# Projections in column tiles of 32, in a re-planned order of steps, in a two-block attention kernel

**Profiler page.** One profiled execution on the slowest core, in us unless ns is written; L12 is line 12 of the kernel. 1 busy time (PEld: TensorE's weight loads), 2 busy tenths in 40 slices (PEclk: granted clock), 3 DMA queues, 4 the chain that ended last, 5 costly groups with the idle time before them and its releaser, 6 DMA issues.

```text
span 980.1 us, 17755 instructions
## 1 busy us (share of the span) xinstructions
PE 787.8 (80%) x6664; PEld 439.5 (45%) x6664; DVE 585.1 (60%) x1223; ACT 527.7 (54%) x1068; POOL 261.9 (27%) x292
## 2 busy tenths in 40 slices
PE   3068888888758888988888888888888998888896
PEld 2034444444323332454544454545455665555464
DVE  5245665666537776557574747474726657666772
ACT  2015555655435565556666575757575655444554
POOL 4033445554313330112121211212222331111111
PEclk9556999999879997879999999999999999898999
DMA  2523323332241312111020202120142323333400
GB/s 69 117 79 84 99 70 108 113 100 72 69 115 38 101 52 72 31 31 52 12 68 6 53 29 52 31 52 1 50 119 72 109 68 99 103 105 113 116 29 15
DMA packets 65741, 67.97 MB, mean 69 GB/s; under 512 B 16084, under 2 KB 59736, under 8 KB 63928
## 3 DMA queue, kind: packets, MB, share of 16 engines
q1 hardware_dynamic: 65128, 66.53, 24.7%
q10 hardware_dynamic: 528, 0.31, 0.1%
HBM read 46.61 MB, written 19.78 MB: 68 GB/s over the span
## 4 chain that ended last, share of the span: by engine, by line
PE 62%; DVE 16%; issue 9%; ACT 5%; DMA 4%; POOL 2%; SPq 1%; POOLq 0%; DVEq 0%; ACTq 0%
PE o_bank L871 14%; PE mx_bank L817 10%; DVE neg_max L1110 10%; PE st_bank L846 8%; PE misc L757 8%; PE misc L654 4%; ACT probs L1034 3%; PE misc L661 3%; PE misc L680 3%; PE misc L765 3%; PE misc L712 3%; DVE rest L1086 3%; DMA qc_rows<-mT 2%; PE misc L734 2%; PE misc L647 2%
## 5 line engine op out<-in xcount | busy, mean ns | idle before, releaser
L1110 DVE TENSOR_REDUCE neg_max<-mx_bank 128x1 f32<-128x512 f32 (+3 forms) x640 | 411.4, 682 | 295.4 <-PE mx_bank L817 293.9
L1034 ACT ACTIVATE probs<-st_bank 128x512 f32<-128x512 f32 (+1 forms) x672 | 360.7, 573 | 259.8 <-PE st_bank L846 259.0
L817 PE MATMUL mx_bank<-k_rows,q_rows 48*128 48x256 bf16 (+2 forms) x768 | 183.4, 360 | 65.2 <-DVE neg_max L1110 51.7
L871 PE MATMUL o_bank<-probs,v_rows 128*32 128x256 f32 (+2 forms) x2688 | 186.6, 394 | 3.0 <-ACT probs L1034 2.1
L846 PE MATMUL st_bank<-q_rows,k_rows 50*128 50x256 bf16 (+1 forms) x1216 | 150.6, 282 | 17.2 <-ACT probs L1034 15.2
L817 PEld LDWEIGHTS mx_bank<-k_rows,q_rows 48*128 48x128 bf16 (+1 forms) x768 | 49.7, 98 | 156.0 <-DVE neg_max L1110 99.6
L871 PEld LDWEIGHTS o_bank<-probs,v_rows 128*32 128x32 f32 (+1 forms) x2688 | 78.0, 113 | 66.4 <-issue 33.5
L846 PEld LDWEIGHTS st_bank<-q_rows,k_rows 50*128 50x128 bf16 (+1 forms) x1216 | 60.2, 98 | 105.6 <-issue 54.5
L757 PE MATMUL misc<-hT,w_ff 128*128 128x256 f32 x320 | 77.1, 388 | 4.9 <-ACT hT L927 4.2
L757 PEld LDWEIGHTS misc<-hT,w_ff 128*128 128x128 f32 x320 | 58.3, 190 | 18.2 <-ACT hT L927 6.0
L1247 POOL CAST qk_parts<-rest 128x512 bf16<-128x512 f32 (+2 forms) x24 | 12.9, 536 | 179.0 <-DVE rest L1086 179.0
(11 more groups left out here) (129 smaller groups left out, 964.2 us busy)
## 6 DMA issues: line engine op xcount, KB each, us to landing
ctx_scr<-ff_buf SPq DMA_DIRECT2D x16, 384.0 KB, 2.6
k_rows<-ctx_scr SPq DMA_DIRECT2D x16, 240.0 KB
k_rows<-ctx_scr SPq DMA_DIRECT2D x24, 160.0 KB
kc_rows<-xT_scr SPq DMA_DIRECT2D x48, 80.0 KB
k_rows<-ctx_scr SPq DMA_DIRECT2D x8, 480.0 KB
qk_parts<-cakv_scr SPq DMA_DIRECT2D x8, 480.0 KB, 4.0
qk_scr<-qk_parts SPq DMA_DIRECT2D x16, 192.0 KB, 2.2
k_rows<-ctx_scr SPq DMA_DIRECT2D x8, 320.0 KB
```

The lines of the kernel that those rows point to most:

```text
L817: last = nc.tensor.matmul(mx_bank[no % MX_BANKS][0:n_q, r * f.nk:(r + 1) * f.nk], q_of(f, b)[row:row + f.rows, slot, q0:q0 + n_q], k_of(f, ...
L871: last = nc.tensor.matmul(o_bank[HW * k:HW * (k + 1), half_of * f.nq:(half_of + 1) * f.nq], v_tile(f, b, kt, ks, GH * g + k), probs[0:ks, ...
L1034: nc.scalar.activation(probs[:, u % P_RING, k, 0:2 * f.nq], bank[:, 0:2 * f.nq], ACT.Exp, scale=f.scale).then_inc(exp_done, 1)
L1110: nc.vector.tensor_reduce(neg_max[c % 2][0:f.n_q, col:col + f.per_bank], mx_bank[no % MX_BANKS][0:f.n_q, 0:f.per_bank * f.nk].rearrange("p ...
```

**Old kernel.**

| what | before |
|---|---|
| time, median of 3 runs | 978.66 us (974.56 to 981.21) |
| the profiled execution: its time, its span | 981.94 us, 980.1 us |
| TensorE matmul busy, instructions | 787.8 us (80%), 6664 |
| TensorE weight load busy | 439.5 us (45%) |
| matmuls of the eleven groups of projections that the change touches (added up) | 265.8 us busy, 1136 instructions |
| VectorE busy | 585.1 us (60%) |
| ScalarE busy | 527.7 us (54%) |
| GpSimd busy | 261.9 us (27%) |
| chain that ended last | PE 62%, DVE 16%, issue 9%, ACT 5%, DMA 4% |
| TensorE busy in 0-25, 25-50, 50-75, 75-100 us | 8.24, 0.00, 17.99, 21.54 us |
| granted clock in the same four | 0.90, 0.50, 0.57, 0.67 |
| TensorE busy, granted clock in 100-250, 250-400 us | 128.41 us, 0.98; 115.42 us, 0.86 |
| the same in 400-550, 550-700, 700-850 us | 131.05, 0.95; 129.85, 1.00; 130.30, 0.98 |

**Reference program.**

```python
# block 0, 20 heads of 8
h1 = _ln(x, n1_g, n1_b)
x = _attn(h1, h1, q1, k1, v1, o1_w, o1_b, heads) + x          # self
h2 = _ln(x, n2_g, n2_b)
x = _attn(h2, context, q2, k2, v2, o2_w, o2_b, heads) + x     # cross
h3 = _ln(x, n3_g, n3_b)
proj = h3 @ ff_w1 + ff_b1                                     # 160 x 1280
a, g = jnp.split(proj, 2, axis=-1)
x = a * jax.nn.gelu(g, approximate=False) @ ff_w2 + ff_b2 + x
# block 1, 8 heads of 20; enc = ctx[:, :508], ca = ctx[:, 508:]
hs = _mha(x @ Wq, enc @ Wk, enc @ Wv)                         # text
ca_q1 = jnp.einsum('btc,th->bch', ca, Wq_ca)
ca_hs1 = _mha(ca_q1, x, x)                                    # cam, 96 queries
ca_hs2 = _mha(ca_hs1 @ Wq, ca @ Wk_ca, ca @ Wv_ca)
out = (hs + spread(ca_hs2)) @ Wout + b_out + x
```

**Change tried.** The change has two parts. First, a function `project` issues a projection as several matmuls of 32 stationary columns each (the last may be narrower), each into its own 32 partitions of the bank, with the same moving operand; it is used for the q, k, v, output and context projections, the feed-forward and the last projection. Transposes, `camq`, `cakv` and `cam2q` stay as they are. Second, the plan is another: the places of the steps come from a table `AT`; the chunks' `MX` steps are placed back from their deadlines; a pass `settled` moves steps of ScalarE and VectorE that empty `misc` banks ahead of steps that wait for later work of TensorE; the sequences 0 and 1 and the context of sequence 0 are prepared earlier; the clearing of buffers is in another order and covers fewer partitions for the context; the late weights are loaded in two parts with the feed-forward's apart; and the `bias` steps of GpSimd, which wait for the late weights, come after the first slots (`b + 2`) rather than before the layernorm of sequence 1.

The diff, cut to its core:

```diff
-CLEARED = ("hT0", "qk", "v1", "hT1", "q2", "Wq", "kctx", "hT2", "ctxT", "cakv", "v2", "Wv", "oT0", "oT1", "o1", "o2", "Wout", "ff1")
-CLEARED_AT = {"hT0": -60, "qk": -60, "v1": -60, "hT1": -46, "q2": -45, "Wq": -44.8, "kctx": -44.6}
+
+CLOSE = 0.8
...
+    "rows_self": 37,
+    "rows_self_by": 1.2,
+    "self": 54.8,
+    "context": 10,
+    "kctx": 12.5,
+    "kctx_by": 2.8,
+    "camq": 2.3,
+    "cakv": 5.5,
+    "rows_cross": 56,
+    "rows_cross0": 39,
+    "rows_cross_by": 2,
...
+CLEARED = ("hT0", "qk", "v1", "kctx", "cakv", "ctxT0", "hT1", "q2", "Wq", "o1", "o2", "Wout", "ff1", "ctxT1", "v2", "Wv", "hT2", "ctxT2", "oT0", "oT1")
+CLEARED_AT = dict(zip(CLEARED, (-60, -60, -60, -44, -43.9, -43.8, -43.7, -43.6, -43.5, -43.4, -43.3, -43.2, -34.9, -31, -30.9, -30.8, -30.7, -30.6, -25, -24.9)))
...
-            self.before_self(b, 20 * b - 48.8)
-            self.context(b, 20 * b + 10)
+            self.before_self(b, 20 * b - AT["self"] if b > 1 else (-40, -30.2)[b])
+            self.context(b, 20 * b - AT["context"] if b else -33)
             self.after_self(b, 20 * (b + 1))
             self.after_cross(b, self.first_slot["cross", b] + CROSS.slots)
             self.last_blocks(b, self.first_slot["cam", b])
-        self.dve.append((-43.5, ("ident_bf",)))
+        self.dve.append((-21, ("ident_bf",)))
+        self.act.append((-34, ("lay", "ctx")))
+        self.act.append((-22, ("lay", "late")))
         for i, name in enumerate(CLEARED):
-            self.dve.append((CLEARED_AT.get(name, -39.5 + 0.7 * i), ("clear", name)))
-        self.sp.append((-33, ("weights",)))
+            self.dve.append((CLEARED_AT[name], ("clear", name)))
+        self.sp.append((-39, ("weights", 0)))
+        self.sp.append((-12, ("weights", 1)))
         for i in range(2):
-            self.dve.append((-49 + 10 * i, ("vones", i)))
+            self.dve.append(((-38, -34.8)[i], ("vones", i)))
         for i in range(ROWS_RING):
-            self.pool.append((-60 + 12 * i, ("kones", i)))
+            self.pool.append(((-60, -42, -18)[i], ("kones", i)))
         for i in range(2):
             self.pool.append((-2 + i, ("kones", ROWS_RING + i)))
             self.pool.append((self.first_slot["cross", B - 2 + i] + CROSS.slots + 7, ("vtext", i)))
         for engine in (self.pe, self.act, self.dve, self.pool, self.sp):
             engine.sort(key=lambda step: step[0])
             engine[:] = [step for _, step in engine]
+        for engine, empties in ((self.act, "A"), (self.dve, "D")):
+            engine[:] = self.settled(engine, empties)
...
+    def settled(self, engine, empties):
+
+
+        at = {step: i for i, step in enumerate(self.pe)}
+        banked = [s for s in self.pe if s[0] in EMPTIED_BY and not (s[0] == "ff2" and s[2] == 0)]
+        again = {s: at[banked[m + MISC_BANKS]] if m + MISC_BANKS < len(banked) else len(at) for m, s in enumerate(banked)}
+        due = [s for s in engine if s[0] in ("hi", "rest") or s in again]
+        due.sort(key=lambda s: again[self.made_by(s)])
+        done, order = set(), []
+        for step in engine:
+            seen = at.get(self.made_by(step), -1)
+            while due and again[self.made_by(due[0])] <= seen:
+                first = due.pop(0)
+                if first not in done:
+                    done.add(first)
+                    order.append(first)
+            if step not in done:
+                done.add(step)
+                order.append(step)
+        return order
...
+        ends, steps, latest = {}, {}, None
+        for c in reversed(range(len(self.chunks))):
+            f, b, groups = self.chunks[c]
+            end = self.first_slot[f.name, b] + GH * f.pairs * groups[0] - LEAD
+            ends[c] = end if latest is None else min(end, latest)
+            steps[c] = 1 if ends[c] == end else CLOSE
+            latest = ends[c] - steps[c] * f.fills * len(groups)
         for c, (f, b, groups) in enumerate(self.chunks):
-            begin = self.first_slot[f.name, b] + GH * f.pairs * groups[0]
-            parts = [key for key in self.fills if key[0] == c]
-            end = begin - LEAD
-            since = end - len(parts) if until is None else until
+            end, parts = ends[c], [key for key in self.fills if key[0] == c]
+            since = end - steps[c] * len(parts)
             for j, key in enumerate(parts):
-                at = since + (j - j % f.tiles + 0.5) * (end - since) / len(parts)
+                at = since + steps[c] * (j - j % f.tiles) + AT["mx"]
                 self.pe.append((at, ("MX", *key)))
-                self.dve.append((at + 1 + 0.3 * (j % f.tiles), ("MX", *key)))
-            self.dve.append((end + 1.6, ("NM", c)))
-            self.pe.append((end + 2.5, ("MT", c)))
-            self.act.append((end + 3.5, ("MT", c)))
-            self.sp.append((end + 4, ("MD", c)))
-            until = end
+                self.dve.append((at + AT["mx_read"] + 0.3 * (j % f.tiles), ("MX", *key)))
...
-        self.pool.append((at + 10.5, ("bias", k, b)))
+        self.pool.append((max(at + AT["bias"], b + 2), ("bias", k, b)))
...
-                    sp.wait_ge(cleared, len(CLEARED))
...
+                    if args[0] == 0:
+                        sp.wait_ge(cleared, CLEARED_NO["Wout"])
+                        for n, src in (("o1", "o1_b"), ("o2", "o2_b"), ("ff2", "ff_b2"), ("out", "b_out")):
+                            sp.dma_start(biases[n][:, :], w[src].rearrange("(o n) -> o n", o=1).broadcast_to([128, D])).then_inc(w_rest, 16)
+                        for n in ("v2", "Wv"):
+                            sp.dma_start(thin[n][0:CD, :], w[n]).then_inc(w_rest, 16)
+                        for n in ("o1", "o2", "Wout"):
+                            sp.dma_start(wide[n][0:HALF, :, :], w[n].rearrange("(c p) n -> p c n", c=2)).then_inc(w_rest, 16)
+                    else:
+                        sp.wait_ge(cleared, CLEARED_NO["ff1"])
+                        sp.dma_start(w_ff1[0:HALF, :, :], w["ff_w1"].rearrange("(c p) n -> p c n", c=2)).then_inc(w_rest, 16)
+                        sp.dma_start(w_ff2[:, :, :], w["ff_w2"].rearrange("(j p) n -> p j n", p=128)).then_inc(w_rest, 16)
+                        sp.dma_start(pick[:, :], w["pick"]).then_inc(w_rest, 16)
...
+            def project(to, weight, rhs, start, stop):
+
+                for j in range(0, weight.shape[1], 32):
+                    last = nc.tensor.matmul(to[j:min(j + 32, weight.shape[1]), :], weight[:, j:min(j + 32, weight.shape[1])], rhs, start=start, stop=stop)
+                return last
...
             def project_tok(bank, lhs, weight):
                 for t in range(TT):
                     for c in range(2):
-                        last = nc.tensor.matmul(bank[:, t * D:(t + 1) * D], lhs[:, c, t * 128:(t + 1) * 128],
-                                                weight[:, c, :], start=(c == 0), stop=(c == 1))
+                        last = project(bank[:, t * D:(t + 1) * D], lhs[:, c, t * 128:(t + 1) * 128],
+                                       weight[:, c, :], start=(c == 0), stop=(c == 1))
                 last.then_inc(misc_full, 1)
             def project_rows(bank, weight, rhs):
                 for o in range(2):
                     for c in range(2):
-                        last = nc.tensor.matmul(bank[0:HALF, o * 256:(o + 1) * 256], weight[:, c, o * HALF:(o + 1) * HALF],
-                                                rhs[:, c, :], start=(c == 0), stop=(c == 1))
+                        last = project(bank[0:HALF, o * 256:(o + 1) * 256], weight[:, c, o * HALF:(o + 1) * HALF],
+                                       rhs[:, c, :], start=(c == 0), stop=(c == 1))
...
-                            last = nc.tensor.matmul(bank[0:size, i * 256:(i + 1) * 256], w_qk[:, c, col:col + size], src[:, c, :],
-                                                    start=(c == 0), stop=(c == 1))
+                            last = project(bank[0:size, i * 256:(i + 1) * 256], w_qk[:, c, col:col + size], src[:, c, :],
+                                           start=(c == 0), stop=(c == 1))
...
-                    nc.tensor.matmul(bank[0:size, :], w_kctx[:, o * 128:o * 128 + size], ctxT[b][:, :], start=True, stop=True)\
+                    project(bank[0:size, :], w_kctx[:, o * 128:o * 128 + size], ctxT[b][:, :], start=True, stop=True)\
...
-                        last = nc.tensor.matmul(bank[:, t * D:(t + 1) * D], ctxT[b][:, (2 * o + t) * 128:(2 * o + t + 1) * 128],
-                                                thin["v2" if f_name == "cross" else "Wv"][:, :], start=True, stop=True)
+                        last = project(bank[:, t * D:(t + 1) * D], ctxT[b][:, (2 * o + t) * 128:(2 * o + t + 1) * 128],
+                                       thin["v2" if f_name == "cross" else "Wv"][:, :], start=True, stop=True)
...
-                            last = nc.tensor.matmul(bank[:, i * 256:(i + 1) * 256], w_ff1[:, c, col:col + 128], src[:, c, :],
```

(143 more changed lines are left out.)

184 lines of the change are left out of this document (94 added, 90 removed).

**After the run.** The edit saved 10.5% of the run time.

The changed kernel takes 876.14 us (median; 872.25 to 879.91) against 978.95 us of before; the ratio is 0.8954, with a 95% interval of 0.8896 to 0.9012. It is 102.8 us faster, and the forecast of 939 us (910 to 966) was too high by 63 us.

The account below looks back on a forecast made before the run. TensorE was taken to bound the kernel once the slots run, and an order of steps to hold the start. 978.7 - 28 (start) - 18 (waits) + 6 (tiles) gave about 939 us, range 910 to 966 us.

Parts of the forecast that it names:

- what the steady part gives back: Behind the start: TensorE's 83 us of short waits for maxima, splits and exponentials should shrink by about a fifth, 18 us.
- The start: Before the slots run: bias behind the first slots, later feed-forward weights, sequence 1 and first context in the hole; 28 us off.
- the rows of sequence 0: At the start: these rows can be loaded some 6 us or more earlier under the new plan.
- The tiles: Projections on TensorE: column tiles cost a little, -20 to +34 us, taken as +6 us.
- the fear that it stays at 0.067 us: Projections: 160-column tiles bound by issue add 34 us; with a weaker start, about 998 us; slower by over 1%: chance 0.03.

**Why the prediction was right in direction and too small by 63 us.**

**The cause.** The gain is the new plan's, not the column tiles'. With the new plan and full-width projections the kernel took 881.25 us (0.8994 of before), with the tiles and the old plan 973.03 us (0.9940), with both 876.14 us (0.8954). The work of TensorE hardly moved (787.8 to 779.1 us busy); its idle time fell by 93 us.

**The step that failed: what the steady part gives back.** The prediction took three rows of waits of TensorE, for maxima, for the emptying of a bank and for exponentials, 83 us, and let about a fifth of it come back, 18 us. ScalarE copies the output bank at the end of each of 32 runs of attention; from the first of these copies to the last the kernel went from 859.5 to 783.0 us, 76.5 us. The sum was mis-sized twice. The base was too small: in those stages TensorE was idle for 133.9 us (859.5 less 725.6 busy), and the profile of before said so, with 115 to 131 us busy in each 150. Left out were above all its waits for transfers behind the start, 29.8 us (15.9, 11.9 and 2.0), all of which went. The share was a guess: idle time fell to 66.3 us, a half and not a fifth, and of the three kinds of waits themselves, 90.9 us in the whole kernel with all their lines, 56.2 were left, so that two fifths came back.

Three parts of the plan were shown to carry it, and a fourth is argued from the traces. They do not add up, as each was taken from the finished plan: in self alone the first two cost 42 us, where the whole gain was 19.8 us.

- The score matmuls for the maxima placed back from their deadlines. With the old spreading alone the kernel took 920.21 us; self lasted 245.3 instead of 214.2 us, TensorE idle for 22 us more, most of it waiting for the step that empties a projection's bank and stands behind maxima and a layernorm's steps in VectorE's list.
- The moved places of the steady steps. With most of the old ones it took 926.26 us: 21 us in cam and text, 11 in self, 8 in the rest of cross. The sooner preparation of the contexts stayed in that run, so its share is open.
- Within these, the order of the transfer queue. With only three pairs of row transfers at their old places, and the orders of the four other engines unchanged to the last instruction, it took 898.98 us, of which 12 us show in the last attention stage; the rest isn't shown to come from the queue. A small transfer of maxima left SyncE's queue 3.1 us after its data were ready, and TensorE waited 8.1 us for them in that stage, in all four times. Before the change the same wait was 15.9 us, and it was in the profile; the prediction did not count it.
- The same queue near the end of self. In the kernel before it issued nothing for 16.0 us, as a transfer for the first cross waited for a buffer, and TensorE waited 11.87 us for rows of self that stood behind. Each kernel with the old plan has that wait, none with the new one; that transfer was not moved alone.

The pass that moves bank-emptying steps ahead was not tried apart. By the code it moves seven steps of VectorE's list in the changed plan, by one to four places, and none of ScalarE's.

**The start: size near, reason half right.** The forecast was 28 us off the path, mainly because a bias step that waits for the late weights would no longer hold the layernorm of sequence 1. The first copy of the output bank comes 27.7 us sooner and the first score matmul for the exponentials 25.3 us sooner (81.8 to 56.5). That the size fits so well is in part luck: in two other kernels with the same plan at the start, full-width projections in one and three pairs of later transfers moved in the other, the first copy came at 91.0 and 90.5 us and not at 82.9, which is 20 us sooner than before. And with that bias step alone moved in the kernel before, the transposes of sequence 1 came 26 us sooner and the score matmuls only 10 us, and the kernel took 970.86 us. Behind the wait of 35 us stood another one: the rows of sequence 0, asked for behind the late weights at 36.45 us and used at 51.76 us. The prediction named these rows, as loaded some 6 us sooner or more; the changed kernel asks for them at 24.94 us, 12.8 us sooner than the kernel before, and uses them at 35.69 us. A long idle time says how long an engine had nothing to do, not how much sooner the end comes without its releaser.

**The tiles: forecast +6 us, measured about -6.** The forecast priced four tiles of 32 columns a little above one full-width matmul. Under the old plan the tiles gave 0.9940 (0.9903 to 0.9977), and under the new one 5 us that the intervals don't tell from nothing. The range of -20 to +34 us held it; the centre leaned to the wrong side. A tile of 256 moving columns cost 0.064 us, four of them 0.257 us against 0.241 of one full-width instruction over all of its group; a tile of 160 columns cost 0.038 us, four of them 0.154 us against 0.174. So the cost of a tile shrank with its columns, and the fear that it stays at 0.067 us did not come true. The page "TensorEngine Tiling (Array Packing)" of the Trainium skill (Performance Considerations, When to Use Tiling) names column tiles for a stationary side of few columns, 64 or 32. Most of these projections have 128, so that they fall outside that rule: the trace agrees that they gain nothing from tiles, with 265.8 us busy before and 265.3 us after for all eleven groups. Its section Instruction Overhead puts a floor of about 60 cycles under a matmul, which is 0.025 us at the full clock of 2.4 GHz (an estimate from that page); the 0.038 us of the smallest tile here lie above it.

**What to carry to other kernels.**

Where one engine is busy for 80% and its waits are short and many, add up all of its idle time by stages before guessing what an order of steps can give back: here 134 us behind the start, of which half came back. Look in it for waits for transfers too, few as they are: here five of them made 28 of these 134 us. Read the in-order transfer queue like an engine: a transfer that an engine needs next is held by whatever is planned ahead of it, be it large or itself waiting for a buffer. Three pairs of row transfers at their old places cost 12 us in their stage. Splitting a full-width matmul in tiles that run side by side changed the busy time of these groups by 2.5% at most (259.3 to 265.8 us) and the kernel by under 1%; decide it by a run.

**What the runs showed that was not expected.**

The granted clock of the start differed between two profiled executions though the orders of the engines there are the same: from 30 to 60 us it was 0.79 in the changed kernel and 0.59 in the one with three pairs of row transfers moved (which come hundreds of us later), and the first copy of the output bank came at 82.9 and 90.5 us:

```profile
30.00:60.00 30.00, 18.32 (x155) 6.11 (x148) 18.57 (x36) 7.03 (x16) 16.77 (x20) 0.79 0.69 174
```

```profile
30.00:60.00 30.00, 21.44 (x166) 7.16 (x158) 15.51 (x29) 6.12 (x15) 16.27 (x19) 0.59 0.70 174
```

TensorE did about the same there (155 and 166 matmul instructions), in 18.32 and 21.44 us. Up to the first copy TensorE was busy for 55.5 and 65.8 us with 564 and 562 matmul instructions, and idle for 27.4 and 24.7 us. So 8 us between two profiles can come from a start at a lower granted clock, with no more work and no more waiting in it, and stages have to be compared one by one.
